# Dense expert stages: the last slice's residual adds between other operations of the router, compare and rank in one instruction

**Profile.** One profiled execution on the slowest core, in us unless ns is written; L12 is line 12 of the kernel. 1 busy time (PEld: TensorE's weight loads), 2 busy tenths in 40 slices (PEclk: granted clock), 3 DMA queues, 4 the chain that ended last, 5 costly groups with the idle time before them and its releaser, 6 DMA issues. The chain is left out here.

```text
span 2108.0 us, 43112 instructions
## 1 busy us (share of the span) xinstructions
PE 1743.9 (83%) x14652; PEld 1206.1 (57%) x14652; DVE 1330.9 (63%) x3904; ACT 1107.9 (53%) x2558; POOL 1120.7 (53%) x1939
## 2 busy tenths in 40 slices
PE   3979999976877877778699988899768887879994
PEld 2668888865433333344355544799724444449884
DVE  3478888845664555466588885454468888745444
ACT  2356666653554767645366655433235766564331
POOL 3146656633454555435566758354266665543475
PEclk9999999998898999989699999899967999899997
DMA  6673000000002000000000000367300000015665
GB/s 147 97 221 92 1 1 1 1 1 0 1 1 51 1 2 1 2 1 1 1 2 2 2 13 34 106 183 201 107 7 18 9 12 2 26 56 144 177 171 151
DMA packets 102402, 107.92 MB, mean 51 GB/s; under 512 B 14314, under 2 KB 81627, under 8 KB 101692
## 3 DMA queue, kind: packets, MB, share of 16 engines
q1 hardware_dynamic: 93548, 87.43, 15.9%
q0 software_dynamic: 8640, 17.74, 2.6%
HBM read 73.86 MB, written 36.44 MB: 52 GB/s over the span
## 5 line engine op out<-in xcount | busy, mean ns | idle before, releaser
L2145 ACT ACTIVATE a2prob<-PS 128x512 f32<-128x512 f32 x256 | 144.0, 598 | 94.6 <-PE PS L1875 94.5
L1625 DVE TENSOR_REDUCE a2mx<-PS 128x4 f32<-128x1024 f32 x128 | 155.6, 1218 | 34.0 <-PE PS L1851 33.1
L2145 ACT ACTIVATE a1prob<-PS 128x384 f32<-128x384 f32 x256 | 116.4, 490 | 70.8 <-PE PS L1875 69.7
L2148 ACT ACTIVATE a0prob<-PS 128x1024 f32<-128x1024 f32 x128 | 127.4, 1027 | 48.0 <-PE PS L1875 47.5
L1625 DVE TENSOR_REDUCE a1mx<-PS 128x6 f32<-128x768 f32 x128 | 121.9, 953 | 47.0 <-PE PS L1858 45.5
L1446 POOL TENSOR_SCALAR_AFFINE_SELECT a1prob<-a1prob 128x256 f32<-128x256 f32 x256 | 98.1, 413 | 61.6 <-ACT a1prob L2145 60.7
L2673 POOL DMA_INDIRECT gy<-rows_out,pos x64 | 61.3, 958 | 65.7 <-DMA rows_out<-m1byo 18.4
L2819 PE MATMUL PS<-m1bxT,m1bwr 128*128 128x256 f32 x360 | 86.2, 382 | 8.9 <-issue 7.0
L2830 PE MATMUL PS<-k_W2e,m1ahid 128*128 x736 | 90.6, 277 | 0.6 <-DVE m1ayo L2717 0.6
L82 PE MATMUL PS<-identb,parts 128*128 128x128 bf16 x1024 | 79.6, 226 | 13.8 <-DVE parts L1640 7.0
L2830 PE MATMUL PS<-k_W2e,m1bhid 128*128 x736 | 89.8, 275 | 0.6 <-DVE m1byo L2717 0.6
(11 more groups left out here) (541 smaller groups left out, 5207.2 us busy)
## 6 DMA issues: line engine op xcount, KB each, us to landing
m1awr<-expert_rows SPq DMA_DIRECT2D x45, 322.0 KB, 3.0
m1bwr<-expert_rows SPq DMA_DIRECT2D x45, 322.0 KB, 3.7
cv_im<-turned SPq DMA_DIRECT2D x48, 129.0 KB, 4.5
rows_in<-la_blank SPq DMA_DIRECT2D x46, 128.0 KB, 2.3
rows_out<-m1ayo SPq DMA_DIRECT2D x46, 128.0 KB, 1.8
m1axin<-rows_in SPq DMA_DIRECT2D x43, 128.0 KB, 3.0
rows_marked<-in_blank_rows SPq DMA_DIRECT2D x23, 130.0 KB, 2.8
m1bxin<-rows_marked SPq DMA_DIRECT2D x23, 130.0 KB, 2.2
```

The lines of the kernel that those rows point to most:

```text
L1625: v.tensor_reduce(mx[:, 2 * j:2 * j + 2, :], bank[:, :, 0:SEG * seg_len].rearrange("p h (s n) -> p h s n", n=seg_len), AX.X, ALU.max).then ...
L2145: act.activation(prob[:, h % RING, 0:n_prob], SB[(b * NH + h) % NSB][:, 0:n_prob], ACT.Exp, scale=scale).then_inc(s["exp"], 1)
L2148: act.activation(prob[:, h % RING:h % RING + EXPS, :], PS[:, h % NSB:h % NSB + EXPS, :], ACT.Exp, scale=scale).then_inc(s["exp"], EXPS)
```

**Starting point.**

| | before |
|---|---|
| median of three executions | 2108.92 us (2108.7 to 2110.11) |
| the profiled execution's own time | 2109.71 us |
| its span in the trace | 2108.0 us |
| PE (TensorE matmul) busy | 1743.9 us (83%) |
| DVE (VectorE) busy | 1330.9 us (63%) |
| ACT (ScalarE) busy | 1107.9 us (53%) |
| POOL (GpSimd) busy | 1120.7 us (53%) |

**Reference program.**

```python
def _L0_ffn_ref(x, router_w, router_b, expert_w, expert_b):
    ...
    xt = x.reshape(-1, D)
    logits = xt @ router_w.T + router_b
    probs = jax.nn.softmax(logits, axis=-1)
    idx = jnp.argmax(logits, axis=-1)
    w = jnp.take_along_axis(probs, idx[:, None], axis=1)[:, 0]
    y_all = jnp.einsum('td,efd->tef', xt, expert_w) + expert_b
    y = jnp.take_along_axis(y_all, idx[:, None, None], axis=1)[:, 0]
    out = (y * w[:, None]).reshape(Bb, Ss, D)
    return out
...
x = x + _L0_ffn_ref(_layernorm(x, axis=-1), ...)
```

**Patch.** The last slice's place becomes 9 instead of 10, and place 9 itself now stands right behind the subtraction of the maximum. The comparison with the maximum and the multiplication by the rank (8 for the first expert to 1 for the last) become one instruction, which compares the difference with zero and multiplies. As the difference is now read by that instruction too, the exponential is written to a tile of its own, `ex`, instead of over the difference.

```diff
--- before.py
+++ after.py
@@ -919,9 +919,9 @@
     EB = E // 2
     SLICES = NT * EB
     BIAS_AT = 4
-    SLOT = (0, 1, 2, 4, 5, 6, 8, 10)
+    SLOT = (0, 1, 2, 4, 5, 6, 8, 9)
     with ExitStack() as ctx:
-        s = semaphores(nc, ctx, name, "zero tick stats mv vareps rstd nm shift r rt rT lg lgb mx d eq rank best hot sum ex w ws wst "
+        s = semaphores(nc, ctx, name, "zero tick stats mv vareps rstd nm shift r rt rT lg lgb mx d rank best hot sum ex w ws wst "
                                       "wsT bias bx acc all side ptick part added")
 
         def sb(nm, shape, dt=F32):
@@ -941,6 +941,7 @@
         lg = sb("lg", [P, U, NT, E])
         mx = sb("mx", [P, U, NT])
         dd = sb("dd", [P, U, NT, E])
+        ex = sb("ex", [P, U, NT, E])
         hot = sb("hot", [P, 2, U, NT, E])
         w = sb("w", [P, U, NT])
         wsT = sb("wsT", [E, U, N])
@@ -1024,7 +1025,8 @@
                 if i + 1 < steps:
                     first_moments(i + 1)
                 ht = tiles(hot[:, par])
-                lt, dt, mt, wt = tiles(lg[:, :, :, :]), tiles(dd[:, :, :, :]), tiles(mx[:, :, :]), tiles(w[:, :, :])
+                lt, dt, xt = tiles(lg[:, :, :, :]), tiles(dd[:, :, :, :]), tiles(ex[:, :, :, :])
+                mt, wt = tiles(mx[:, :, :]), tiles(w[:, :, :])
                 beside(0)
                 beside(1)
                 beside(2)
@@ -1045,17 +1047,16 @@
                 v.tensor_reduce(mt, lt, AX.X, ALU.max).then_inc(s["mx"], 1)
                 v.wait_ge(s["mx"], i + 1)
                 v.tensor_tensor(dt, lt, spread(mt, E), ALU.subtract).then_inc(s["d"], 1)
+                beside(9)
                 finished(v, s["side"], (i - 1) * NT * U * EB - 1)
                 v.wait_ge(s["d"], i + 1)
-                v.tensor_tensor(ht, lt, spread(mt, E), ALU.is_equal).then_inc(s["eq"], 1)
-                beside(9)
-                v.wait_ge(s["eq"], i + 1)
-                v.tensor_tensor(ht, ht, first, ALU.mult).then_inc(s["rank"], 1)
+                v.scalar_tensor_tensor(out=ht, in0=dt, scalar=0.0, in1=first, op0=ALU.is_equal,
+                                       op1=ALU.mult).then_inc(s["rank"], 1)
                 beside(10)
                 v.wait_ge(s["rank"], i + 1)
                 v.tensor_reduce(mt, ht, AX.X, ALU.max).then_inc(s["best"], 1)
                 v.wait_ge(s["ex"], i + 1)
-                v.tensor_reduce(wt, dt, AX.X, ALU.add).then_inc(s["sum"], 1)
+                v.tensor_reduce(wt, xt, AX.X, ALU.add).then_inc(s["sum"], 1)
                 beside(11)
                 v.wait_ge(s["best"], i + 1)
                 v.tensor_tensor(ht, ht, spread(mt, E), ALU.is_equal).then_inc(s["hot"], 1)
@@ -1199,7 +1200,8 @@
 
             def prepare_exp(i):
                 act.wait_ge(s["d"], i + 1)
-                act.activation(dd[:, :, :, :], dd[:, :, :, :], ACT.Exp).then_inc(s["ex"], 1)
+                finished(act, s["sum"], i - 1)
+                act.activation(ex[:, :, :, :], dd[:, :, :, :], ACT.Exp).then_inc(s["ex"], 1)
 
             def prepare_wsT(i):
                 act.wait_ge(s["wst"], i + 1)
```

**Effect.** The edit saved 0.92% of the run time.

| | before | after |
|---|---|---|
| median | 2110.11 us (2108.7 to 2120.53, 5 executions) | 2092.09 us (2090.11 to 2098.11, 5 executions) |
| ratio, with its 95% interval | | 0.9908 (0.9886 to 0.9931) |
| span of the profiled execution | 2108.0 us | 2096.4 us |
| first weighting to last add, stage m0a | 92.2 us | 83.7 us |
| first weighting to last add, stage m0b | 92.5 us | 83.7 us |

The account below looks back on a forecast made before the run. A loop over all engines, closed by VectorE's router chain, was taken to bound the expert stages at 12.03 us a step. Held steps saving 0.9 us, others 0.3, gave about 4.8 us a stage, 9.4 for two: 2099.5 us, range 2092 to 2107.

Parts of the forecast that it names:

- the adds, reading PSUM, would not be held by GpSimd's add: Last two residual adds on VectorE: could start when the subtraction ends, 577.99 instead of 579.39 us, 1.4 us earlier.
- the merged compare-and-rank would still be held: Merged VectorE instruction in a held step: still waits for GpSimd's add, but no adds (0.59 us) follow it.
- the weights would come about 0.4 us earlier: VectorE's weights, at 568.47 us before: about 0.4 us earlier, as no adds follow the held instruction.
- 0.9 us for a held step: Saving of each held step in the expert stages: 0.4 to 1.26 us, taken as 0.9.
- The lower bound: Least saving of a held step: 0.4 us, by which the weights come earlier.
- the upper one: Most saving of a held step: 1.26 us, TensorE's idle time before its next products, expected to close.
- Half the steps held: Rank multiplication's median of 664 ns, between 191 and 1140: about half a stage's steps held, the other three or four save some 0.3 us.
- The forecast way to a slower kernel: Shifted router: four instructions each held by a different GpSimd add, 0.6 us more in 14 steps, 2117 us; slower by over 0.2%: 0.07.

**Why the prediction was half the size.**

**The main cause of the gain.** In the steps where GpSimd adds its half of the experts to the residual, VectorE's instructions with two SBUF operands are held until the running GpSimd add ends. Before, the rank multiplication was held so, for 1.14 us, with the last two residual adds behind it, for which TensorE's next product waited. After, the adds start as soon as the subtraction ends. A steady step fell from 12.03 to 10.76 us, and the two expert stages from 184.8 to 167.5 us, which is the 18.0 us of the whole time within its uncertainty. With GpSimd's adds left out of the old kernel, the multiplication took 0.19 us in every step and the step 10.40 us; with the two residual adds moved ahead and nothing merged the step took 10.97 us.

**What held.** It was forecast that the adds, reading PSUM, would not be held by GpSimd's add: the pair took 0.60 us beside it. That the merged compare-and-rank would still be held: 1.00 us. That the weights would come about 0.4 us earlier: from the end of the subtraction to the weighting it took 2.50 us (577.99 to 580.49) before and 2.10 us (574.36 to 576.46) after.

On such holds the Trainium skill, page "SBUF — State Buffer", section "Who interferes with whom", says that a VectorE instruction with two SBUF inputs contends with a GpSimd instruction that reads SBUF, and that the later one blocks until the first is done. The traces agree: 1.14 us beside GpSimd's add against 0.19 us without it, and no hold of the instructions that read PSUM.

**The step that failed first: 0.9 us for a held step, a middle between 0.4 and 1.26.** The lower bound was by how much the weights come earlier, the upper one TensorE's idle time before its first product. The saving was 1.27 us (12.03 to 10.76), at the upper end. The turn of the weights on TensorE needs both the weights and the product ahead of it. Before, it wasn't the weights that set it, as the timeline of the kernel before shows (start, duration, engine, instruction; in brackets the idle time and what ended it):

```profile
579.78 1.98 PE L1158 MATMUL PS<-k_ew,m0arT 128*128 128x512 f32 x4 [1.89 <-DVE X L1094]
...
580.49 0.19 DVE L1068 TENSOR_TENSOR m0ahot<-m0ahot,m0aw 128x32 f32<-128x32 f32 x1
...
581.60 0.60 PE L82 MATMUL PS<-k_ident,m0ahot 128*8 128x128 f32 x4
```

The weights are ready at 580.68 us and are turned only at 581.60 us, 3.61 us after the subtraction's end, as the late product stood ahead. After, the product starts 0.32 us after the subtraction's end instead of 1.79, so 1.47 us earlier, and the turn follows the weights, 2.34 us after the subtraction's end (574.36 to 576.70). The difference is 1.27 us, the whole saving of the step: the 0.4 us by which the weights come earlier, and nearly all of the 0.92 us by which the turn stood behind them (580.68 to 581.60). No averaging was needed: the later of the two inputs moved away, and the other's distance stood in the trace before.

**A wrong row for the gap.** The forecast took 1.26 us of TensorE's idle time from one step. In the next ones it is 1.89 us. The gap chosen ends a step of 13.09 us, part of which lay at the lower clock, so that TensorE was late itself (four products took 2.57 us where 1.88 is usual). That the saving of 1.27 us equals this 1.26 us is luck: it is not the gap that limits it.

**Half the steps held, a second term too small.** The forecast took four held steps of a stage, from the median of one instruction, 664 ns between 191 and 1140. But the hold falls on whichever instruction meets the add: in one step of each stage it was the compare (0.97 and 1.22 us), not the multiplication, so that five steps were held, and the weighting was held as well in the last step but one of the first stage (1.11 us). The steps, in us from one weighting to the next, the last column up to the end of the last add:

| stage | 1 | 2 | 3 | 4 | 5 | 6 | 7 | end |
|---|---|---|---|---|---|---|---|---|
| m0a before | 12.02 | 12.01 | 13.09 | 12.02 | 12.03 | 12.23 | 10.46 | 8.36 |
| m0a after | 11.96 | 11.36 | 10.77 | 10.76 | 10.76 | 10.75 | 9.24 | 8.14 |
| m0b before | 10.58 | 12.02 | 12.02 | 13.11 | 12.03 | 14.01 | 10.39 | 8.37 |
| m0b after | 11.62 | 11.37 | 10.77 | 10.76 | 10.77 | 11.05 | 9.24 | 8.14 |

Five steps a stage, 3 to 7, save 1.15 us or more, and step 2 saves 0.65; the three that save over 2 us hold a clock drop before. The first of m0b is longer after by 1.04 us, at a granted clock of 0.85 against 0.95; in another trace of the same kernel it took 10.60 us.

**A term that was missing: TensorE's clock.** Three steps before, of 13.09, 13.11 and 14.01 us, lie at mean granted clocks of 0.87, 0.87 and 0.90, beside steps at 0.98 to 1.00; part of each is at the lower of the two levels, 1.2 GHz. The first two are 1.06 and 1.08 us longer than 12.03; the third is 1.70 us longer than the same step at the full clock, 12.31 us in a second trace of the old kernel. Together that is 3.8 us. Each slow part begins 0.1 to 1.4 us after the start of a product before which TensorE had stood idle for 1.87 to 1.89 us. After, idle for 0.40 to 0.71 us there, every step but the first of a stage is at 1.00. That the drops go with the idle time is borne out by filling it, in one trace: with three unused products in the old kernel's gap, all steps after the first were at 1.00 and none lasted over 12.84 us. How much the drops cost varies: the second trace of the old kernel had two, of 13.20 and 13.06 us, 1.2 and 0.8 us over the same or a like step at the full clock (12.02 and 12.23).

**The sum as it came out.** 17.3 us for both stages: 14.5 us for the shorter chain, where 9.4 us were forecast, and 3.8 us of clock drops that weren't counted, less the 1.0 us that the first step of m0b lost at its lower clock. So some two thirds of what the forecast missed lies in the held steps, in their price and their number, and the rest in the clock. The forecast way to a slower kernel, a hold at each of four comparisons and weightings, didn't occur: after, the one-hot comparison and the weighting took 0.18 to 0.19 us in every step.

**What stays open.** How many drops an execution of the old kernel has was seen in two traces only, so the split into 14.5, 3.8 and 1.0 us is that of the traced pair. Why an idle time of 1.9 us brings a drop in some steps and none in others wasn't settled, nor whether it is the shorter idle time or the added work that keeps the clock when the gap is filled.

**What to carry to other kernels.**

Look for instructions that take several times their shortest time: such a hold shows as a duration, not as idle time, and whatever stands behind it in the program is late without any wait of its own. Put work that isn't held, and for which another engine waits, ahead of an instruction that is; and count held steps by the length of the step, since the hold moves from one instruction to the next. Where an engine waits for two things, find which of them ends last now and how far the other is behind: that distance, not a middle of bounds, is the gain.

**What the hardware showed that was not expected.**

Two halves of a change can each give nearly all of it: moving the adds alone gave 1.06 us a step, merging compare and rank alone 1.17, both together 1.27. The merge works through GpSimd's rhythm: between two of its adds, chained by a semaphore, lie 0.18 us. The VectorE instruction that follows the held subtraction starts in that gap, 0.02 us before GpSimd's next add, and takes its 0.19 us, while this add takes 1.30 instead of 1.26 us. Which instruction has that gap decides which one is held.

A TensorE that does more, unused work can keep its clock, as one trace shows: with its idle time cut from 1.89 to 0.59 us by unused products, the steady steps lasted 12.03 us as before and the drops inside the stages were gone. It didn't pay here: the second step and the end of each stage became 0.8 us longer.
